# Expert gate: the four largest by DVE's match and replace, weights split at the copy out of PSUM

**Profile.** How to read it: one execution, slowest core, us unless ns; L and a number is a source line. 1 busy time by engine, 2 the same in 40 slices (tenths; PEclk the granted TensorE clock), 3 DMA queues, 4 the chain that set the end, 5 groups by cost and what they waited for, 6 DMA issues and landing times.

```text
span 159.3 us, 4547 instructions; the slowest of 8 cores (157.4 to 159.3 us)
## 1 busy us (share of the span) xinstructions
PE 146.3 (92%) x1764; PEld 113.1 (71%) x1764; DVE 120.8 (76%) x329; ACT 96.0 (60%) x239; POOL 62.5 (39%) x84
## 2 busy tenths in 40 slices
PE   5999899999998999999996998899999789999970
PEld 4866465685666877876674676577998669999970
DVE  2778897968466794677699769848998999588663
ACT  3447898959547876577796888704359334333410
POOL 5289395999984459600678100100110000010001
PEclk9999999999999999999999999999999999999996
DMA  3010213014986000076000000000000000001001
GB/s 89 12 34 28 89 44 90 6 66 113 202 177 179 0 4 4 0 166 120 0 4 0 4 0 2 4 4 0 0 4 0 2 2 4 0 0 37 0 0 33
DMA packets 7039, 6.07 MB, mean 38 GB/s; under 512 B 739, under 2 KB 6378, under 8 KB 7018
## 3 DMA queue, kind: packets, MB, share of 16 engines
q1 hardware_dynamic: 6640, 5.64, 14.3%
q10 hardware_dynamic: 378, 0.14, 0.3%
HBM read 5.01 MB, written 0.77 MB: 36 GB/s over the span
## 4 chain that ended last, share of the span: by engine, by line
PE 60%; DVE 13%; issue 13%; ACT 8%; POOL 3%; POOLq 1%; DVEq 0%; ACTq 0%
PE T L1058 10%; PE O L1219 9%; ACT probs L973 7%; PE S L1192 7%; PE S L1183 6%; DVE neg_max L712 4%; PE T L1294 3%; PE T L1074 3%; PE S L1264 2%; PE S L1265 2%; PE S L1266 2%; POOL qp L500 2%; PE Y L1067 2%; DVE act L825 1%; PE Y L1064 1%
## 5 line engine op out<-in xcount | busy, mean ns | idle before, releaser
L712 DVE TENSOR_REDUCE neg_max<-S 128x1 f32<-128x512 f32 x64 | 41.1, 685 | 15.6 <-PE S L1192 15.4
L973 ACT ACTIVATE probs<-S,neg_max 128x512 f32<-128x512 f32 x64 | 43.4, 689 | 4.0 <-DVE neg_max L712 3.9
L1058 PE MATMUL T<-ident,probs 128*128 128x128 f32 x256 | 33.7, 273 | 2.0 <-issue 0.8
L1058 PEld LDWEIGHTS T<-ident,probs 128*128 128x128 f32 x256 | 28.7, 141 | 3.2 <-ACT probs L973 1.7
L981 ACT ACTIVATE probsT<-T 128x512 f32<-128x512 f32 x35 | 20.8, 600 | 16.8 <-PE T L1058 16.7
L471 POOL TENSOR_TENSOR stats<-stats,mhalf 128x2 f32<-128x2 f32 (+1 forms) x7 | 5.2, 746 | 54.4 <-DVE stats L601 54.4
L1016 ACT ACTIVATE act<-S,late_cols 128x256 f32<-128x256 f32 x30 | 14.2, 474 | 20.3 <-PE S L1266 19.6
L719 DVE COPY probsT<-T 128x512 f32<-128x512 f32 x29 | 19.8, 682 | 1.2 <-PE T L1058 1.2
L1183 PE MATMUL S<-k_stack,qc 96*32 96x512 f16 (+11 forms) x320 | 20.0, 339 | 0.7 <-ACT k_stack L964 0.4
L1219 PE MATMUL O<-probsT,v_pad 128*32 128x128 f32 x512 | 19.8, 278 | 0.2 <-ACT v_pad L1033 0.2
L1192 PE MATMUL S<-toep,qp 128*128 128x264 f16 (+23 forms) x128 | 18.5, 267 | 0.0
(11 more groups left out here) (202 smaller groups left out, 223.4 us busy)
## 6 DMA issues: line engine op xcount, KB each, us to landing
toep<-embedding_lines_dram SPq DMA_DIRECT2D x2, 192.0 KB
k_stack<-splits_dram SPq DMA_DIRECT2D x3, 128.0 KB, 2.5
q_stack<-splits_dram SPq DMA_DIRECT2D x3, 96.0 KB, 2.2
x_in<-in_L_attn_x SPq DMA_DIRECT2D x1, 256.0 KB, 3.3
splits_dram<-h_sb SPq DMA_DIRECT2D x1, 256.0 KB, 2.0
out_dram<-xn SPq DMA_DIRECT2D x2, 128.0 KB, 1.9
splits_dram<-act SPq DMA_DIRECT2D x1, 192.0 KB, 2.3
w<-in_L_ffn_sw SPq DMA_DIRECT2D x2, 64.0 KB, 3.8
```

The lines of the kernel that those rows point to most:

```text
L712: V.tensor_reduce(neg_max[:, t:t + 1], S[t % NS][:, :], AX, ALU.max, negate=True).then_inc(s_m, 1)
L973: A.activation(probs[:, t % NE, :], S[t % NS][:, :], ACT.Exp, bias=neg_max[:, t:t + 1], accum_out=sums[:, t:t + 1]).then_inc(s_e, 1)
L1058: last = pe.transpose(bank[:, t * P:(t + 1) * P], src[:, t, :], ident[:, :])
```

**Old kernel.**

- median of 3 runs: 160.26 us (160.24 to 160.42)
- the profiled execution: 161.07 us, span of its slowest core 159.3 us
- granted clock, median of the cores of each die: 0.997 and 0.996
- busy share of the span: TensorE, DVE, ScalarE, GpSimd: 92%, 76%, 60%, 39%
- chain that ended last, by engine: TensorE 60%, DVE 13%, issue 13%, ScalarE 8%
- attention with the first gate between its tiles: up to about 108 us
- second gate between the expert blocks: 121.7 to 129.7 us

**Reference program.**

```python
scores = softmax(xf @ gw + gb)                          # T x 32
scores_g = scores.reshape(T, 8, 4)
group_scores = sum(top_k(scores_g, 2)[0], axis=-1)
gidx = top_k(group_scores, 4)[1]                        # 4 of 8 groups
masked = where(keep[:, :, None], scores_g, -inf).reshape(T, 32)
indices = top_k(masked, 4)[1]                           # 4 of 32 experts
cw = zeros((T, 32)).at[arange(T)[:, None], indices].add(scores at indices)

# then, for every expert e
h = silu(xf @ w1[e] + b1[e]) * (xf @ w3[e] + b3[e])
y = y + cw[:, e] * (h @ w2[e] + b2[e])
```

**Change tried.** The pick of the four largest was: take the eight maxima, compare with the fourth (greater, equal), count the greater ones, number the equal ones by a scan, and keep as many as fill up to four. Now DVE's match and replace puts a mark (-2) over each of the four maxima in a copy; sentinels of -1 fill the other four places of the eight that are looked for, with four such values behind the data for them to match. The pick works on the exponentials as they are; the division by their sum is a tensor of its own (`shares`) that joins in the last product. That product writes all three copies of the weights at once. The split into high and low moves behind the transposes: ScalarE copies the scaled weights to float16 (for the high and the low rows), then DVE overwrites the low rows with the remainder. The gate of each half has nine steps instead of more, given out one by one in the first half and 3, 2, 1, 1, 1, up to 2 after blocks 9 to 14 in the second. ScalarE has one more small exponential ahead of its wait for the second half's maxima.

```diff
@@ -74,14 +74,15 @@
           logits=9, logit_max=8, gate_exp=9, gate=9, weightsT=16,
           output=20, rstd3=22)
 NORM_STEPS = {2: 4, 3: 2, 4: 2, 5: 2}
-GATE_ALSO = {9: 10, 10: 3, 11: 3, 12: 3, 13: 3, 14: 3}
-GATE_STEPS = {t: 2 for t in range(59, 65)}
+GATE_ALSO = {9: 3, 10: 2, 11: 1, 12: 1, 13: 1, 14: 2}
+GATE_STEPS = {t: 1 for t in range(59, TILES + LAG)}
 EARLY = 1
 ALSO_ACT = (47, 49, 59)
 PIECES = 6
 WARM = (3, 5, 1, 1, 2, 5)
 NA13 = 4
 CW_SCALE = 4096.0
+ABSENT, GONE = -1.0, -2.0
 
 
 def on_act(t):
@@ -142,7 +143,6 @@
         to_rows = sb("to_rows", [P, 3, 2 * DK], F16)
         to_all = sb("to_all", [P, HG, QT, 2, DK], F16)
         mhalf = sb("mhalf", [P, NT])
-        zeros = sb("zeros", [P, EXPERTS])
         mask_tmp = sb("mask_tmp", [P, HEADS])
         rows = sb("rows", [P, 4, P])
         ones_row = rows[0:1, 3, :]
@@ -195,8 +195,10 @@
         x2_hl = sb("x2_hl", [P, 2, SEQ], F16)
         gate = sb("gate", [P, HT, EXPERTS])
         gs = sb("gs", [P, 5, HT])
-        gt = sb("gt", [P, 8, HT, EXPERTS])
-        cw_hi = sb("cw_hi", [P, HT, EXPERTS], F16)
+        gt = sb("gt", [P, 4, HT, EXPERTS])
+        shares = gt[:, 3, :, :]
+        sel = sb("sel", [P, HT, 112])
+        top = sel[:, :, 96:112]
         cwx = sb("cwx", [P, HT, 3, EXPERTS])
         cwT_hl = sb("cwT_hl", [P, SEQ], F16)
         cwT = sb("cwT", [P, SEQ])
@@ -315,6 +317,7 @@
         s_cw = sem("gate_weights_ready")
         s_cwp = sem("gate_weightsT_in_psum")
         s_cwt = sem("gate_weightsT_ready")
+        s_cwh = sem("gate_weightsT_high")
         s_cwb = sem("gate_weightsT_for_biases")
         s_w13 = sem("expert_weights_split")
         s_pool = sem("gpsimd_steps")
@@ -475,11 +478,11 @@
             pool.wait_ge(s_xn1, NT)
             mask(pool.memset(v_pad[:, :, :], 0.0))
             mask(pool.memset(rows[:, 0, :], 0.0))
-            mask(pool.memset(zeros[:, :], 0.0))
             mask(pool.memset(cwT_hl[CW_HI:, :], 0.0))
             mask(pool.memset(cwT[:, :], 0.0))
             mask(pool.memset(cwT[0:1, :], 1.0))
             mask(pool.memset(gt[:, :, :, :], 0.0))
+            mask(pool.memset(sel[:, :, :], ABSENT))
             assert count[0] == N_MASK, count[0]
 
             def content_queries(tiles):
@@ -754,32 +757,18 @@
                 V.tensor_reduce(gs[:, 0, :], Y[:, HN:HN + HT * EXPERTS].rearrange("p (t e) -> p t e", t=HT), AX,
                                 ALU.max, negate=True).then_inc(s_gm, 1)
 
-            def pick4(src, w, dst, tmp):
-
-                top, more, eq, place = tmp
+            def take4(src, dst, mark):
+
                 for t in range(HT):
                     last = V.max(top[:, t, 0:8], src[:, t, :])
                 yield from then(last)
-                fourth = top[:, :, 3:4].to_broadcast([P, HT, w])
-                V.tensor_tensor(more, src, fourth, ALU.is_gt)
-                yield from then(V.tensor_tensor(eq, src, fourth, ALU.is_equal))
-
-                V.tensor_reduce(gs[:, 2, :], more, AX, ALU.add, negate=True)
                 for t in range(HT):
-                    last = V.tensor_tensor_scan(place[:, t, :], eq[:, t, :], zeros[:, 0:w], -float(TOPK), ALU.add, ALU.add)
+                    four = top[:, t, :].rearrange("p (a b) -> p a b", a=2)[:, :, 0:TOPK]
+                    last = V.match_replace(dst[:, t, :], four, src[:, t, :], mark)
                 yield from then(last)
-                for t in range(HT):
-                    last = V.scalar_tensor_tensor(eq[:, t, :], place[:, t, :], gs[:, 2, t:t + 1], eq[:, t, :], ALU.is_le,
-                                                  ALU.mult)
-                yield from then(last)
-                yield from then(V.tensor_tensor(dst, more, eq, ALU.add))
 
             def gate_weights(n):
                 dve.wait_ge(s_ge, n + 1)
-                yield from then(V.reciprocal(gs[:, 1, :], gs[:, 4, :]))
-                yield from then(V.tensor_tensor(gate[:, :, :], gate[:, :, :],
-                                                gs[:, 1, :].unsqueeze(2).to_broadcast([P, HT, EXPERTS]), ALU.mult))
-
                 ng = HT * GROUPS
                 pairs = gate[:, :, :].rearrange("p t (g q) -> p (t g) q", q=PER_GROUP) \
                     .rearrange("p n (a c) -> p n a c", a=2)
@@ -789,31 +778,37 @@
                 V.tensor_tensor(big, pairs[:, :, :, 0], pairs[:, :, :, 1], ALU.max)
                 yield from then(V.tensor_tensor(both, pairs[:, :, :, 0], pairs[:, :, :, 1], ALU.add))
                 V.tensor_tensor(two[:, 0, :], big[:, :, 0], big[:, :, 1], ALU.add)
-                yield from then(V.tensor_tensor(two[:, 1, :], both[:, :, 0], both[:, :, 1], ALU.max))
-                yield from then(V.tensor_tensor(two[:, 3, :], two[:, 0, :], two[:, 1, :], ALU.max))
-                keep = gt[:, 3, :, 0:GROUPS]
-                yield from pick4(two[:, 3, :].rearrange("p (t g) -> p t g", t=HT), GROUPS, keep,
-                                 [gt[:, 4 + k, :, 0:GROUPS] for k in range(4)])
-
-                masked = gt[:, 1, :, :]
-                by_four = "p t (g q) -> p t g q"
-                yield from then(V.tensor_tensor(masked.rearrange(by_four, q=PER_GROUP),
-                                                gate[:, :, :].rearrange(by_four, q=PER_GROUP),
-                                                keep.unsqueeze(3).to_broadcast([P, HT, GROUPS, PER_GROUP]), ALU.min))
-                chosen = gt[:, 2, :, :]
-                yield from pick4(masked, EXPERTS, chosen, [gt[:, 4 + k, :, :] for k in range(4)])
+                V.tensor_tensor(two[:, 1, :], both[:, :, 0], both[:, :, 1], ALU.max)
+                yield from then(V.reciprocal(gs[:, 1, :], gs[:, 4, :]))
+                scores, marked = sel[:, :, 0:GROUPS + TOPK], sel[:, :, 12:12 + GROUPS + TOPK]
+                V.tensor_tensor(scores[:, :, 0:GROUPS], two[:, 0, :].rearrange("p (t g) -> p t g", t=HT),
+                                two[:, 1, :].rearrange("p (t g) -> p t g", t=HT), ALU.max)
+                yield from then(V.tensor_tensor(shares, gate[:, :, :],
+                                                gs[:, 1, :].unsqueeze(2).to_broadcast([P, HT, EXPERTS]), ALU.mult))
+                yield from take4(scores, marked, GONE)
+
+                masked, left = sel[:, :, 24:24 + EXPERTS + TOPK], sel[:, :, 60:60 + EXPERTS + TOPK]
+                for t in range(HT):
+                    kept = marked[:, t, 0:GROUPS].unsqueeze(2).to_broadcast([P, GROUPS, PER_GROUP])
+                    last = V.scalar_tensor_tensor(masked[:, t, 0:EXPERTS].rearrange("p (g q) -> p g q", q=PER_GROUP), kept,
+                                                  GONE, gate[:, t, :].rearrange("p (g q) -> p g q", q=PER_GROUP),
+                                                  ALU.is_equal, ALU.mult)
+                yield from then(last)
+                yield from take4(masked, left, GONE)
                 if n:
                     dve.wait_ge(s_cwp, n)
-                cw = cwx[:, :, 2, :]
-                yield from then(V.tensor_tensor(cw, chosen, masked, ALU.mult))
-                yield from then(V.tensor_scalar(cw_hi[:, :, :], cw, CW_SCALE, None, ALU.mult))
-                V.tensor_copy(cwx[:, :, 0, :], cw_hi[:, :, :])
-                V.scalar_tensor_tensor(cwx[:, :, 1, :], cw, CW_SCALE, cw_hi[:, :, :], ALU.mult,
-                                       ALU.subtract).then_inc(s_cw, 1)
+                for t in range(HT):
+                    last = V.scalar_tensor_tensor(cwx[:, t, :, :],
+                                                  left[:, t, 0:EXPERTS].unsqueeze(1).to_broadcast([P, 3, EXPERTS]), GONE,
+                                                  shares[:, t, :].unsqueeze(1).to_broadcast([P, 3, EXPERTS]),
+                                                  ALU.is_equal, ALU.mult)
+                last.then_inc(s_cw, 1)
 
             def weightsT(n):
-                dve.wait_ge(s_cwp, n + 1)
-                V.tensor_copy(cwT_hl[0:CW_HI, half(n)], CW[n][0:CW_HI, 0:HN]).then_inc(s_cwt, 1)
+                dve.wait_ge(s_cwh, n + 1)
+                at = slice(EXPERTS, CW_HI)
+                V.scalar_tensor_tensor(cwT_hl[at, half(n)], CW[n][at, 0:HN], CW_SCALE, cwT_hl[at, half(n)], ALU.mult,
+                                       ALU.subtract).then_inc(s_cwt, 1)
 
             def hidden(m):
 
@@ -993,6 +988,8 @@
                 A.activation(x2_hl[:, 0, half(n)], Y[:, 0:HN], ACT.Copy).then_inc(s_xT2, 1)
 
             def gate_exp(n):
+                if n:
+                    A.activation(gs[:, 3, :], mhalf[:, 0:HT], ACT.Exp)
                 act.wait_ge(s_gm, n + 1)
                 if n:
                     act.wait_ge(s_cw, n)
@@ -1005,6 +1002,8 @@
             def weightsT(n):
 
                 act.wait_ge(s_cwp, n + 1)
+                A.activation(cwT_hl[0:CW_HI, half(n)], CW[n][0:CW_HI, 0:HN], ACT.Copy,
+                             scale=CW_SCALE).then_inc(s_cwh, 1)
```

**Predicted.** In the second half's expert blocks TensorE was taken to run at full pace, idle only when waiting for DVE. Sum: 160.26 - 1.3 (four waits) - 0.3 (tail) + 0.1 (added work) = 158.8 us, 8 in 10 between 158.1 and 159.9.

**Outcome.** Run time went down by 1.0%.

The changed kernel takes 158.88 us (158.50 to 159.13, 6 runs), the kernel before beside it 160.40 us (160.24 to 160.90, 6 runs); ratio 0.9897, 95% interval 0.9876 to 0.9918. It is faster by about 1.5 us, or 1.0%.

A forecast was written before the change was run, and what follows sets the result against it.

The forecast's parts named there:

- The amount of gate work: DVE, second half's gate: short operations shrink from about 5.7 to 3.3 us, with match and replace 0.3 to 0.4 us a pair.
- The size of the second gate's gain: Second half's expert blocks: TensorE's four waits for DVE's product, 1.75 us, shrink to 0.2 to 0.5 us, gaining about 1.3 us.
- TensorE needs them about one block after the transposes, so it should just fit, losing 0 to 0.2 us: Hand-over of transposed weights from ScalarE to DVE: one 0.4 us step longer, costing TensorE 0 to 0.2 us.
- the strongest way to slower: DVE waits for ScalarE's weights copy, second gate ends a block late, TensorE stalls over two blocks: 161.0 us; slower overall 0.07.
- spreading the steps over six blocks: Second gate's DVE work goes in ones and twos over six expert blocks, where DVE has 0.36 us to spare each.
- The attention tail: Gate steps ahead of the last maxima: one per tile instead of two brings those maxima forward by 0.2 to 0.3 us.
- The extra exponential and the hand-over: Added work: ScalarE's exponential, some 0.2 us mostly hidden, and ScalarE-to-DVE weights hand-over losing 0 to 0.2 us; summed as +0.1.

**Why the prediction was right, and where a step of it missed.**

Forecast were 158.8 us, as a gain of 1.3 us between the expert blocks, 0.3 us in the attention tail, and 0.1 us given back by what is added. Measured were 158.88 us against 160.40 us before, 1.5 us: by the stages of one core, 1.23 us between the expert blocks and 0.36 us in the tail.

**The main cause of the gain** is that the gate of the second half has less work on DVE, which stands between the expert blocks and was what TensorE waited for. In the kernel before, the spreading matmul waited four times for a product that DVE made late, and TensorE lost 2.44 us; in the changed kernel these waits are gone. Of all that was changed, the shorter pick by match and replace carries most: with the old compare-and-scan pick put back and its steps placed early (the last after block 12, as before), three such waits returned and the kernel took 159.67 us (ratio 0.9956), against 158.46 us (0.9856) for the changed kernel with its gate placed early (the last step after block 11). TensorE's stretch of expert blocks was 48.39 and 47.12 us, 1.27 us apart. The remaining 0.53 us, from 48.92 us in the kernel before to 48.39, belong to the other changes together (no scaling ahead of the pick, split moved to the copy, six and not ten of the steps after block 9); they were not tried one by one.

**The amount of gate work: right.** I estimated that DVE's second gate shrinks from 5.7 to 3.3 us. The rows of the changed kernel's second gate, up to its closing product, add up to 3.5 us. The operation without a row, match and replace, was put at 0.3 to 0.4 us for a pair, and took 0.41 us for the pick over 36 values. The Trainium skill, page "VectorE: DVE Perf Modes", section "Two Vector instructions with no wait between them", counts it as two instructions, a load of the values and the replacement; the trace agrees, with 0.08 and 0.18 us.

**The size of the second gate's gain: right sum, from two errors that cancel, which is luck.** The forecast was that four waits of 1.75 us in all, which stand between the expert blocks of the first half and not the second, shrink to 0.2 to 0.5 us. I took the waits as the 1.75 us that the timeline gives in brackets. They cost 2.44 us: counted by starts of the spreading matmuls, four steps of 2.07, 1.70, 1.94 and 1.57 us stood where 1.21 us is the pace. A bracket counts only from the modelled end of the last matmul, which comes about 0.17 us after the next one could have started, and so misses 0.17 us each time. At these four matmuls 0.25 us is left in the changed kernel, as forecast. Against the larger gain, it has a loss that I did not count, 0.97 us, next.

**The step that missed: "TensorE needs them about one block after the transposes, so it should just fit, losing 0 to 0.2 us".** "Them" are the second half's transposed gate weights. I looked at what comes behind the transposes, ScalarE's and DVE's copies, and the changed kernel loses nothing there. What I didn't look at is what comes ahead of them. The closing product of the second gate stands after block 14 of DVE, and the transposes after the matmuls of block 16 wait 0.77 us for it. With that step a block earlier the wait was gone and the ratio went from 0.9897 to 0.9864, by the stages 0.47 us; 0.24 us were then lost behind the transposes, as DVE came late to the weights' remainder. The case that I named as the strongest way to slower, 161.0 us, did have the gate end a block too late, but with DVE waiting for ScalarE's copy of the weights. The late end came, at 0.97 us; DVE started on the weights' remainder 0.03 us after that copy ended, and 0.07 us after its own product before. And spreading the steps over six blocks, which I counted as a help, is none for this gate: with all steps after blocks 9 to 11 the expert blocks took 47.12 us, against 47.69 us spread out and 47.22 us spread out with the last step a block earlier. After block 9 DVE waits 0.78 us for ScalarE in any case, while that loads silu's table for 1.28 us, so steps placed there cost little. The kernel before with its gate spread over the blocks took 162.49 us, ratio 1.0110, in part because some cores fell to the lower clock.

**The attention tail: right, and for the reason given.** The forecast was that one gate step per tile, where two stood, brings the last row maxima forward by 0.2 to 0.3 us; the stage became 0.36 us shorter. It comes from the steps being single, not from the shorter pick: with the old pick in single steps the tail was 15.13 to 15.15 us, as in the changed kernel, and with the new pick in steps of two it was 16.02 us, against 15.51 us before (159.65 us in all). So "one by one" is worth 0.87 us here, where DVE's row maxima wait behind the gate.

**The extra exponential and the hand-over, put at 0.1 us: small, and not tried alone.** The exponential takes 0.20 us on ScalarE, and the next exponential starts 0.11 us behind it. It brings no table load forward: that ran for 1.28 us straight after the silu of block 9 in both kernels. Counted from the spreading matmul ahead of it, the silu behind the exponentials starts 0.10 us later than in the kernel before (3.60 us, not 3.50). Since DVE then waits for that silu, some of the 0.04 + 0.20 us that TensorE still loses at the next two spreading matmuls may be due to it; no run took it out.

**What to carry to other kernels.**

When one engine's side work is slotted between the blocks of another, price it twice: how much of it there is against the slack per block, and where its last step lands against its first reader. Put it where the engine idles anyway (here behind a table load), and one step at a time only where something critical queues behind it. Here the last step's place was worth 0.47 us and the rest of the spreading 0.10 us. Count a recurring wait by the distance of starts against the undisturbed pace, not by the idle time in brackets, and compare the same core of two traces.

**What the runs showed that I had not expected.**

An idle stretch of TensorE was followed by the lower clock on some cores and not on others. In the kernel before with its second gate spread out, every core waited 1.79 or 1.80 us at the transposes. On cores 0, 3 and 4 the clock then fell from 2.4 to 1.2 GHz: on core 0 it reads 0.82, 0.50 and 0.82 in the three stretches from 130 to 136 us and 1.00 before and after, and the expert stretch took 51.34 us, against 49.68 us on core 6, whose clock stayed at 1.00 throughout. That is 1.7 us beyond what the wait itself cost. Before the fall TensorE on core 0 was busy for 1.66 us in each of the two stretches from 124 to 128 us and for 0.92 us from 128 to 130 us; on core 6, which kept its clock, for 1.68, 1.78 and 0.24 us. The changed kernel's wait of 0.77 us, and one of 1.35 us at the same place with the old pick put back, brought no such fall on any core of the traced execution. But executions without a trace have single cores at a mean clock of 0.980 to 0.985 as well, with spans of 158.3 to 159.7 us: seven of eighteen with the old pick put back in one or the other placement, and 3 of 13 of the kernel before, timed beside them. No execution of the changed kernel has a core under 0.991. So the shorter waits of the old pick may now and then be followed by the low clock too, and the ratios of these runs, unlike their stages, may hold a little of it; no trace here shows it. The Trainium skill, page "TensorE: Matmul & The Clock Gate", section "What's actually happening", says that the throttled clock is the default and that activity releases it. The trace agrees in that the clock came back, to 1.00 from 136 us on, while TensorE was busy without a gap; why three cores of eight fell and five did not, no run here shows.
